# Four-layer transformer on eight cores: layer 0's stack transfers on ScalarE's queue, another order of preparation, other dummy matmuls

### Which function is being tuned?

```
x = L0(x, cond, ctx)        # windows of 64 tokens, rolled by 32; top-16 cross attention; SwiGLU
x = L1(x, cond, ctx, masks) # masked self attention over 512 tokens, rotary; cross attention; GELU (tanh)
x = L2(x, cond, ctx, mask)  # full self attention; masked cross attention; GELU (erf)
x = L3(x, cond, ctx)        # full self attention; cross attention; GELU (tanh)

def _topk_cross_attn(h, ctx, ...):            # layer 0
    scores = einsum('bqhd,bkhd->bhqk', q, k) / sqrt(D)
    top_s, top_i = jax.lax.top_k(scores, 16)
    attn = softmax(top_s)
    o = einsum('bhqk,bhqkd->bqhd', attn, gathered values)
```

### Which lines change?

1. In layer 0 the stack transfers are issued by ScalarE on its own queue, in place of SyncE. In the other layers SyncE issues them as before.
2. SyncE waits for `modulate(1)` before it issues the load of layer 1's weights (1,280 KB).
3. The order: layer 0's context row comes after the parts of half 0; `modulate(1)` comes after half 0's second window scores, which is `("wscores", 0, 1)`; the context rows of layers 2 and 3 come after the transfer of the maxima of the layer before. Half 1's front steps are ranked 1 us earlier in layers 2 and 3 too, and not in layer 0 alone.
4. The dummies between `mask(8)` (layer 0's forward part) and layer 1's maxima are gone; four dummies are put ahead of half 1's first scores in layers 1 and 2.
5. One of the two memsets of layer 0's stack goes from VectorE to GpSimd.

```diff
-            if step[0] in ("stats", "norm", "turn", "project", "parts", "stacked", "values") and step[1:3] == (0, 1):
+            if step[0] in ("stats", "norm", "turn", "project", "parts", "stacked", "values") and step[2] == 1 and step[1] != 1:
                 rank -= EARLY
...
+    need(("ctx_row", 0), ("parts", 0, 0, 3))
+    need(("modulate", 1), ("wscores", 0, 1))
...
             need(("ctx_keys", l), ("maxima", l - 1, 1, 14, None))
+            need(("ctx_row", l), ("max_turn", l - 1, 1))
...
-        if ("maxima", 1, 0, 0, None) in seen:
+        if ("scores", 1, 0, 0) in seen:
...
-        elif ("mask", 8) in seen:
-            bank = 4
...
+        if step[0] == "scores" and step[2:] == (1, 0):
+            s.append(("warm", 1, 4))
...
+            sp.wait_ge(S["mod_in"], 24)
             sp.dma_start(W[:, 1, :], weights[1]).then_inc(S["late_w"], 16)
...
             def parts(l, g, k):          # SyncE
+                if l == 0:
+                    return
                 if k == 0:
-                    if l <= 1:
-                        sp.wait_ge(S["stack_odd" if l else "stack_even"], 2)
+                    if l == 1:
+                        sp.wait_ge(S["stack_odd"], 2)
...
+            g_.memset(words(0, 0), 0.0).then_inc(S["stack_even"], 1)     # GpSimd
...
+            def parts(l, g, k):          # ScalarE
+                if l or k == 1:
+                    return
+                if k == 0:
+                    act.wait_ge(S["stack_even"], 2)
+                act.wait_ge(S["f_part", g], k + 1)
+                for r, (a, b) in enumerate(zip(QUERY_PART, KEY_PART)):
+                    if max(a, b) == (0, None, 1, 2)[k]:
+                        act.dma_start(stacks[r:P:8, 0, g, :, :, :],
+                                      qkp[g].rearrange("p w r n -> p (w r) n")[:, a:3 + b + 1:3 + b - a, :]).then_inc(
+                            S["st_in", g], 16)
...
             def warm(bank, n):
-                if bank == BANK_P[0]:
-                    pe.wait_ge(S["mask_in_place"], 4)
+                if bank == BANK_M[1]:
+                    turned[0] += 1
+                    pe.wait_ge(S["m_T", 1], turned[0])
...
-            for w_, value in ((0, 0.0), (1, ONE_PAIR)):
-                v.memset(words(0, w_), value).then_inc(S["stack_even"], 1)
+            v.memset(words(0, 1), ONE_PAIR).then_inc(S["stack_even"], 1)     # VectorE
```

More of the change, by code:

```diff
@@ L1025, in _ @@
             table = {"modulate": modulate, "ctx_keys": ctx_keys, "ctx_products": ctx_products, "mask": mask,
-                     "ctx_values": ctx_values, "ctx_norm": ctx_norm, "turn": turn, "project": project,
+                     "ctx_values": ctx_values, "ctx_norm": ctx_norm, "turn": turn, "project": project, "parts": parts,
                      "values": values, "wexp": wexp, "wturn": wturn, "rows_out": rows_out, "over_turn": over_turn,
@@ L1409, in attend @@
                 ins.then_inc(S["b_pv"], 1)
+            turned = [0]
             def warm(bank, n):
-                if bank == BANK_P[0]:
-                    pe.wait_ge(S["mask_in_place"], 4)
+                if bank == BANK_M[1]:
+                    turned[0] += 1
+                    pe.wait_ge(S["m_T", 1], turned[0])
                 for _ in range(n):
```

### Where does the old version spend its time?

One profiled execution on the slowest core, in us unless ns is written; L12 is line 12 of the kernel. 1 busy time (PEld: TensorE's weight loads), 2 busy tenths in 40 slices (PEclk: granted clock), 3 DMA queues, 4 the chain that ended last, 5 costly groups with the idle time before them and its releaser, 6 DMA issues.

```text
span 577.4 us, 8248 instructions; the slowest of 8 cores (567.6 to 577.4 us)
## 1 busy us (share of the span) xinstructions
PE 454.4 (79%) x3009; PEld 219.9 (38%) x3009; DVE 320.2 (55%) x1093; ACT 221.7 (38%) x486; POOL 77.9 (13%) x94
## 2 busy tenths in 40 slices
PE   5827596763877779999988887798999787678886
PEld 2416436342753112223444541132345462112343
DVE  7424369899565765901565467792167448700441
ACT  1303147563222105466544420167754432066122
POOL 5403013543210000000000100001000010000000
PEclk8755657765898558999999975598899887579698
DMA  7750100000004001000000012200000011000000
GB/s 209 210 135 10 37 1 2 2 1 1 0 2 110 0 14 81 1 4 1 2 0 1 5 51 55 94 1 3 2 0 1 2 40 29 18 3 2 0 1 10
DMA packets 15455, 16.46 MB, mean 29 GB/s; under 512 B 2041, under 2 KB 14006, under 8 KB 14902
## 3 DMA queue, kind: packets, MB, share of 16 engines
q1 hardware_dynamic: 15270, 15.86, 10.3%
q10 hardware_dynamic: 144, 0.07, 0.0%
HBM read 9.67 MB, written 0.13 MB: 17 GB/s over the span
## 4 chain that ended last, share of the span: by engine, by line
PE 30%; issue 24%; DVE 15%; ACT 4%; DMA 2%; SPq 2%; POOL 1%; ACTq 0%; POOLq 0%; DVEq 0%
PE PS L1039 25%; PE PS L1273 3%; DVE minus_max L1740 2%; DVE minus_max L1744 2%; SPq L722 1%; DMA stacked<-hidden 1%; ACT room L1012 1%; DVE hidden L1580 1%; POOL rstd L798 1%; DVE minus_max_first_keys L1744 1%; DVE room L1671 1%; ACT room L855 1%; PE PS L1223 1%; DMA stacked<-max_rows 1%; DVE room_layer L1701 1%
## 5 line engine op out<-in xcount | busy, mean ns | idle before, releaser
L1039 PE MATMUL PS<-stacked 64*128 64x256 bf16 (+2 forms) x672 | 101.7, 326 | 34.3 <-DMA stacked<-hidden 23.6
L1012 ACT ACTIVATE room<-PS 128x512 f32<-128x512 f32 x160 | 86.9, 595 | 51.9 <-PE PS L1039 49.2
L1039 PEld LDWEIGHTS PS<-stacked 64*128 64x128 bf16 (+1 forms) x672 | 28.8, 108 | 120.1 <-DMA stacked<-hidden 24.8
L1039 PE MATMUL PS<-room,values 128*32 128x256 f32 (+1 forms) x896 | 60.9, 379 | 5.7 <-issue 3.3
L798 POOL TENSOR_TENSOR rstd<-ve,minus_half 128x2 f32<-128x2 f32 x22 | 15.6, 709 | 278.2 <-DVE ve L1575 278.1
L1039 PE MATMUL PS<-ctx_products,h_channels 128*128 128x308 f32 x112 | 51.1, 544 | 1.3 <-ACT h_channels L855 1.0
L1736 DVE CUSTOM_DVE_ANT_0 biased_scores<-PS,self_bias 128x512 bf16<-128x512 f32 x64 | 40.5, 687 | 17.4 <-PE PS L1039 17.4
L1039 PE MATMUL PS<-ones_bf 128*128 128x512 bf16 x134 | 47.5, 452 | 2.8 <-DVE rope L1560 1.8
L1039 PE MATMUL PS<-h_channels,weights 128*128 128x256 f32 x110 | 37.6, 491 | 5.2 <-ACT h_channels L855 5.0
L855 ACT ACTIVATE room<-PS 77x512 f32<-77x512 f32 (+1 forms) x40 | 23.2, 591 | 46.1 <-PE PS L1273 31.5
L1640 DVE RECIPROCAL hidden<-PS 128x32 f32<-128x32 f32 x14 | 5.0, 354 | 53.8 <-PE PS L1223 53.8
(11 more groups left out here) (165 smaller groups left out, 706.4 us busy)
## 6 DMA issues: line engine op xcount, KB each, us to landing
stacked<-hidden SPq DMA_DIRECT2D x42, 128.0 KB, 2.5
weights<-in_weights SPq DMA_DIRECT2D x3, 1280.0 KB, 5.6
weights<-in_weights SPq DMA_DIRECT2D x1, 1088.0 KB
cross_probs<-in_ada_cols SPq DMA_DIRECT2D x1, 896.0 KB, 14.7
room<-in_ada_gates SPq DMA_DIRECT2D x1, 704.0 KB, 10.2
room_layer<-in_gate_rows SPq DMA_DIRECT2D x1, 704.0 KB, 12.5
out_bias<-in_bias_rows SPq DMA_DIRECT2D x1, 640.0 KB, 16.3
rope<-in_rope SPq DMA_DIRECT2D x1, 512.0 KB, 22.1
```

Of the source, the lines that this page charges most:

```text
L1012: a_.activation(GP[:, n % 3, i, :], PS[:, BANK_B[g][(2 * grp + i) % 3], :], ACT.Exp).then_inc(S["b_exp"], 1)
L1039: return t_.matmul(o, a, m, start=start, stop=stop, **kw)
```

### How long did it take before?

| what | value |
|---|---|
| time, median of 2 runs | 580.82 us (576.69 to 584.94) |
| the profiled execution: its time, its span on the slowest core | 579.25 us, 577.4 us |
| spans of the 8 cores | 567.6 to 577.4 us |
| busy: PE, PEld, DVE, ACT, POOL | 79%, 38%, 55%, 38%, 13% |
| granted TensorE clock, mean of the profiled core | 0.793 |
| DMA moved | 16.46 MB, mean 29 GB/s |

### What was expected?

Layer 0's start was taken as bound by a transfer, TensorE idle 12.43 us until half 0's stack lands. The terms 13 - 1 - 1 + 1 = 12 us saved gave 567 us, 8 times in 10 between 558 and 577.

### Faster or slower?

The edit cost 1.7% of the run time.

The changed kernel is slower: 590.34 us in the median of 11 runs (588.23 to 591.89), against 580.99 us for the kernel before in 10 runs beside it (576.69 to 589.55). The ratio is 1.0166, with a 95% interval of 1.0129 to 1.0203.

A forecast was written before the change was run, and what follows sets the result against it.

The forecast's parts named there:

- The dummies' removal: Ahead of layer 1's maxima: taking out the dummies was allowed 1 us lost, since VectorE paces the maxima.
- The stack: Layer 0's start: half 0's stack was to land 8 us earlier, at about 31 us, once out of the weights' queue.
- The second window scores: Layer 0, half 0: they were to follow the first by about 4 us, in place of 9.1, saving 5 us more.
- the 12 us of gain in layer 0: The forecast's sum, 13 - 1 - 1 + 1 = 12 us, nearly all from layer 0's earlier stack and window scores.
- free of other waits but for 1 us: Layer 0: of the 13 us gained, about 1 us was expected lost to waiting on other steps.
- The late weights: Layer 1's weights, issued later, were expected near 50 us, ahead of the first top-k; the danger was holding it.
- the scenario named for the other side: Late weights hold the first top-k and the clock stays lower through layer 1's front: about 586 us; slower had chance 0.05.
- The order of layers 2 and 3: Layers 2 and 3: context rows placed behind the maxima were to save about 1 us.

### Why the forecast of 567 us was wrong

**The main cause of the slowdown is the removal of 21 dummy matmuls that stood between 160 and 190 us, from layer 0's forward part to layer 1's maxima.** With these 21 put back, and everything else of the change kept, the kernel took 582.88 us against 580.67 us for the kernel before (ratio 0.9995, 0.9950 to 1.0041), where the changed kernel takes 1.0166 times the time of before. Putting back only the four dummies ahead of layer 1's first scores left it at a ratio of 1.0143. This is shown for the changed kernel, with its new start of layer 0; with the dummies changed alone in the kernel before, no loss of time was established. What changes with the 21 is TensorE's granted clock: on one core it was 0.73 between 175 and 190 us before, 0.57 after, and 0.84 with the 21 back. From 230 to 320 us TensorE was then busy for 87.07 us with 574 matmuls in the changed kernel, at a clock of 0.81, and for 82.32 us with 629 when the 21 were back, at 1.00.

Point by point:

- *The dummies' removal was forecast to cost 1 us, since the maxima behind them are paced by VectorE.* This is the step that failed and that sets the sign. For the gap itself it held: from layer 0's last addition to the first maxima it took 17.9 us in the median of the eight cores, against 17.1 us before. The maxima themselves were not slower, 24.1 us in both kernels: from 190 to 215 us the clock is 0.50 in both, and VectorE is the one waited for. The cost comes behind them. Layer 1 took 176.4 us between the last additions of layer 0 and of layer 1, against 163.7 us before and 165.3 us with the 21 dummies put back, and about 12 us of that stayed to the end. A gap filler was priced by the stage in which it runs; what it was worth showed in the stages behind, where TensorE sets the time and where the clock was higher with it.
- *The stack was forecast to land 8 us earlier.* On the profiled core it was 9.4 us, but that core of the kernel before was its latest. Over the eight cores the first window scores moved from 35.7 to 30.9 us, 4.8 us. So they came at the time that was forecast, and the gain was oversized because the time before was read from one core. Nor did the other queue make the transfers faster: for half 0's six, 8.3 us to landing against 8.1 us before, in the median of the cores. They were issued earlier, the last of them at 25.0 us in place of 28.6 us. In the kernel before SyncE first issued the context row's three transfers, for 6 us, and the stack's followed; on its profiled core they began at 25.69 us, behind this row:

```profile
19.56 6.01 SPq L732 DMA_DIRECT2D ctx_score_bias<-ctx_score_row_parts  x3
```

  The 1,280 KB of weights, which landed at 31.5 to 37.1 us before, are no longer among the transfers of that stretch either. No run tells apart what the queue, the order and the late weights each gave.
- *The second window scores were forecast 4 us behind the first, for 5 us more.* They came 6.5 us behind, 36.60 after 30.08, 2.6 us less than the 9.1 us before. But what follows them did not move with them. The shift and scale matmuls now come behind the second window scores in TensorE's order, and their evaluation on VectorE still stands ahead of the second window's subtraction in that engine's order. In the timeline of the kernel after, VectorE waits 5.59 us for them and only then subtracts, 9.7 us after the scores began, where it was 5.5 us in the kernel before:

```profile
44.66 0.17 DVE L1476 TENSOR_TENSOR mod<-PS,columns 128x14 f32<-128x14 f32 x1 [5.59 <-PE PS L1059]
...
46.29 1.22 DVE L1646 TENSOR_TENSOR room<-PS,cross_max 128x1024 f32<-128x1024 f32 x1
...
49.63 1.23 ACTq L941 DMA_DIRECT2D stacked<-hidden  x2
...
50.90 1.06 ACT L960 ACTIVATE room<-room 128x1024 f32<-128x1024 f32 x1 [2.43 <-issue]
```

- *That ScalarE now issues the transfers was not priced at all.* The last two rows show its price: the input of that window's exponentials was ready at 47.5 us, but ScalarE first evaluated the context's values (48.14 us), waited for half 1's last parts, issued two transfers in 1.23 us, and started them at 50.90 us. In the kernel before they followed the subtraction at once, which ended at 55.34 us on its profiled core:

```profile
54.12 1.22 DVE L1624 TENSOR_TENSOR room<-PS,cross_max 128x1024 f32<-128x1024 f32 x1
...
55.37 1.06 ACT L940 ACTIVATE room<-room 128x1024 f32<-128x1024 f32 x1 [2.29 <-DVE room L1624]
```

  Over the eight cores this is where the gain ends: the subtraction starts at 47.1 us in place of 50.4 us in the median, the exponentials at 51.7 us in place of 51.6 us.
- *So the 12 us of gain in layer 0 were not there,* and this is the second step that failed. The path from the stack to the end was taken as free of other waits but for 1 us, and ScalarE's own order stood in it. The first addition to x came at 64.2 us against 64.7, the third at 131.6 against 131.7. With layer 0's start changed and nothing else, the ratio was 0.9922 (0.9834 to 1.0010), no measurable gain, and that addition came at 65.6 us.
- *The late weights were named as a danger and did no harm.* They landed 6.1 us after their issue at 46.40 us, and GpSimd had them multiplied by their gates at 54.66 us; the first top-k began at 71.49 us. Of the scenario named for the other side, 586 us by late weights and a low clock, the half about the clock is what happened. The clock was lower in the front of layer 1 too (0.57 in place of 0.73), but the time was lost in its attention and its forward part.
- *The order of layers 2 and 3* was forecast to save 1 us. With it put back the kernel stayed at a ratio of 1.0151 (1.0049 to 1.0252), so it is not the main cause. It saved nothing that is seen, and may cost: with it put back, the last addition of layer 3 came 4.2 us earlier in the median of the eight cores (579.3 us against 583.5 us), which the times are too coarse to confirm.

What stays open: why the clock of layer 1 hangs on these 21 dummies when it is at 0.50 anyway from 190 to 215 us between the two, and why the changed kernel keeps the loss. With the dummies changed alone, layer 1 took 170.1 us in place of 163.7, but the last addition came at 571.3 us, where it was 571.0 before; with layer 0's start changed as well, the loss stayed (ratio 1.0151 against 0.9922 with the dummies kept). The order of layers 2 and 3 seems to have a part in this. On the nine cores with the new order whose layer 1 took 171.7 to 172.2 us (four in the changed kernel, five with the four dummies of the gap put back), layers 2 and 3 took 242.5 us. With the order of before they took 232.5 us on the three such cores with the dummies changed alone, and 232.4 to 242.1 us on the five such cores of the changed kernel with the order put back. No run separates a shift in the moment at which the dense part begins on each core from the lower clock ahead of it.

### What carries over to other kernels?

Before dummies are taken out ahead of a stage that TensorE paces, read the granted clock of the stages behind on all cores, and look for the cost there and not in the gap alone. An early landing is worth only what the next consumer makes of it: with static orders on each engine, read what stands ahead of the consumer in its own queue, and count a DMA issue on a computing engine, with its wait, as work of that engine. When two profiles are compared, take the same event on all cores, since the slowest core of one run is a sample from its tail (9.4 us of gain here, against 4.8 in the middle of the cores).

### What did the runs show of the hardware?

A third level of TensorE's granted clock. Between 230 and 320 us four cores of the changed kernel, two in the run with the order of layers 2 and 3 put back, and two in the run with layer 0's start changed alone, stood at 0.81 throughout, neither the 0.50 nor the 1.00 of the other stretches. The rows go the same way: eight matmuls of the attention took 0.73 us there (core 7, about 256 us) and 0.64 us at 1.00 in the kernel before, 14% longer.

The Trainium skill, in "TensorE: Matmul & The Clock Gate", section "Seeing it yourself", tells of a peak-current limiter that takes a whole die to 13/16 of the clock (81.2%) once three of its cores run dense matmuls. The level agrees. The reach does not: here cores 0 and 1 of one die and 6 and 7 of the other were at 0.81 while the other two cores of each die were at 1.00 from 230 to 300 us, with all of them over 92% busy (23.22 us or more of 25 between 250 and 275 us), and in the kernel before all eight were at 1.00 there. The measurement decides.

The transfers that ScalarE issues share the DMA engines with the backlog of the other queue. How long 128 KB take depends on when they are issued: on core 0 half 0's six were issued at 15.4 to 20.4 us and took 10.3 us in the median, landing at 25.4 to 30.2 us, while the 512 KB that SyncE had issued at 9.1 us landed at 29.3 us; on core 2 they were issued at 22.0 to 26.4 us and took 4.0 us. The Trainium skill, in "DMA: Bandwidth & Descriptors", section "Queues, rings and completion order", says that the two issuing engines own a ring each on the same 16 DMA engines, which are served in turn; this trace agrees.
